# Moving TensorE's transposes between the shared products and the pairs of gates

## The chip, the core and the metric

The kernel runs on one core of one Trainium2 chip. The metric is the time of one execution on the device in microseconds (us); several executions are taken and their median is told. The profiles come from the hardware profiler. PE is TensorE's matmul, PEld its weight load, DVE is VectorE, ACT is ScalarE, POOL is GpSimd and SP is SyncE.

## The reference

The input `x` is 8 batches of 512 tokens of 256 features. Two residual blocks follow each other. The first runs a recurrence over the tokens (tanh of `x @ Wx + h @ Wh + b`), and then a long convolution of its states. The second turns the sum `x1` into gates, runs a gated recurrence by cumulative sums, and feeds a mixture of experts beside one expert that all tokens share:

```
forget, input = sigmoid(x1 @ W_f.T + b_f), sigmoid(x1 @ W_i.T + b_i)
total = forget + input + EPS
candidate = x1 @ W_h.T + b_h
log_cumprod = cumsum(log(forget / total + EPS), axis=1)
scaling = exp(log_cumprod[:, -1:] - shifted(log_cumprod))
hidden = cumsum(scaling * (input / total) * candidate) + exp(log_cumprod) * h0
logits = hidden @ router_w + router_b          # 16 experts, the two best
shared = (silu(hidden @ sw_gate) * (hidden @ sw_up)) @ sw_down
x = x1 + hidden + shared + (the two chosen experts' outputs, weighted)
```

## The kernel before

Each engine has its own program, written out by hand; engines meet by semaphores. An engine takes its instructions in the order in which they are written, so a wait of one holds all that is written behind it.

After the recurrence and the convolution comes the stage that this study is about. It works on four groups `p` = 0 to 3 of two batches each. A batch has two halves of 128 features, so a group has four tiles `n` of 128 features x 512 tokens. For one group the engines do the following.

- TensorE turns a batch of `x1` with 8 transposes (`x1_turned`, records under L613); ScalarE copies them out (`x1_out`, L901). It makes a tile's forget and input gates (`gate_pair`, L654) and its candidate (`candidate`, L654).
- ScalarE takes the sigmoid (`gates`, L909), the logarithms (L914, L915) and the exponentials (`exponentials`, L920 to L923). VectorE makes sums and scans between them (L1185 to L1198), and then the hidden state of each tile (`hidden`, L1205 to L1208).
- For the group before, `p - 1`, whose hidden states are ready: TensorE makes the router's logits (`logits`, L639), turns the hidden states of both batches (`hid_turned`, L628; ScalarE copies them out in `hid_out`, L929), makes the shared expert's first products of one batch in three thirds of the 352 hidden features (`shared_gate_up`, L704; ScalarE copies them out in `gate_up_out`, L938 and L939), and the ranks of the tokens in their experts (`ranks`, L648). VectorE reads the logits (`route_logits`, L1213 to L1216), picks the experts (`route_choice`, L1224 to L1234) and works out the rows that the tokens go to (`route_slots`, L1241 to L1260). GpSimd then scatters the hidden rows by those (L442).

PSUM has 8 banks. Transposes and logits use banks 6 and 7, the gates and the shared products 0 to 5. A transpose waits until ScalarE has emptied its bank. `hid_turned` of a group's first batch also waits until VectorE has read the logits out of bank 6 (`s_z`, counted up by L1216), and that of the second batch until ScalarE has copied out the first (`s_hev`, by L929).

ScalarE's order in a group is: four times `gates`, four times `logarithms`, `x1_out` of both batches, `gate_up_out` of third 0, `exponentials` of tiles 0 to 2, `gate_up_out` of third 1, `exponentials` of tile 3, `route_exponentials` (L932), `hid_out` of both batches, `gate_up_out` of third 2. VectorE's order is: gate sums and scans of four tiles, `hidden` of tile 0, `route_logits`, `hidden` of tile 1, `route_choice` (which waits for `route_exponentials`), `hidden` of tile 2, `route_slots` (which waits for `ranks` in its middle), `hidden` of tile 3.

In group 0 TensorE has no work of a group before; in group 3 it has no next batches to turn. After group 3 come `shared_down` (L731), the shared expert of the last batches and the 16 routed experts.

Of the kernel before, what the change touches and what calls it, by code (L numbers as in the profile page):

```python
# [14 lines left out]
B, S, D = 8, 512, 256  # L15
# [38 lines left out]
def build(nc, x_tok, x_steps, h0_rec, h0_gate, wx_d, wh_d, b_rec_d, a_bc_d, a_q_d, dt_bc_d, dt_q_d, c_q_d, d_k_d,  # L54
# [5 lines left out]
    with ExitStack() as ctx:  # L60
# [202 lines left out]
        def shared_banks(nf):  # L263

            if nf < 3 * AHEAD:
                return ((0, 1), (4, 5), (4, 5))[nf % 3]
            return nf % 2, 2 + nf % 2
# [205 lines left out]
        def _(pe):  # L473
# [132 lines left out]
            def x1_turned(b):  # L606
                for c in range(C):
                    if b == 6:
                        pe.wait_ge(*((s_hev, 3), (s_idx, 1))[c])
                    elif b >= 1:  # L610
                        pe.wait_ge(s_x1ev, 2 * (b - 1) + c + 1)
                    for tb in range(TB):
                        last = nc.tensor.transpose(ps[:, 6 + c, tb * P:(tb + 1) * P], xtok[:, 4 * b + tb, c * P:(c + 1) * P], ident[:])  # L613
                    last.then_inc(s_x1tr, 1)

            def hid_turned(b):
                pe.wait_ge(s_hid, 2 * b + 2)
                for c in range(C):
                    if b % 2 == 1:
                        pe.wait_ge(s_hev, 2 * (b - 1) + c + 1)  # L620
                    elif c == 0:
                        pe.wait_ge(s_z, b // 2 + 1)
                    elif b + 5 < B:
                        pe.wait_ge(s_x1ev, 2 * (b + 5) + 2)
                    else:
                        pe.wait_ge(s_idx, b // 2)
                    for tb in range(TB):
                        last = nc.tensor.transpose(ps[:, 6 + c, tb * P:(tb + 1) * P], hidT[:, c, 4 * b + tb, :], ident[:])  # L628
                    last.then_inc(s_htr, 1)

            def logits(g):
                if 2 * g + 5 < B:
                    pe.wait_ge(s_x1ev, 2 * (2 * g + 5) + 1)
                else:
                    pe.wait_ge(s_hev, 4 * g - 1)
                pe.wait_ge(s_hid, 4 * g + 4)
                for c in range(C):
                    for j in range(J):
                        last = nc.tensor.matmul(ps[Q * j:Q * j + Q, 6, 0:GR * Q].rearrange("p (r q) -> p r q", q=Q), rw[:, c],  # L639
                                                hidT[:, c, GR * g:GR * g + GR, Q * j:Q * j + Q], start=c == 0, stop=c == C - 1,  # L640
                                                skip_group_check=True, tile_position=(0, Q * j))
                last.then_inc(s_lg, 1)

            def ranks(g):
                pe.wait_ge(s_cnt, g + 1)
                pe.wait_ge(s_hev, 4 * g + 4)
                for h in range(2):
                    last = nc.tensor.matmul(ps[:, 7, h * GR * NE:(h + 1) * GR * NE], tri[:, h], rt[g][:, 9], start=True, stop=True)  # L648
                last.then_inc(s_rank, 1)

            def gate_sum(n, q):
                b, z = n // C, n % C
                for c in range(C):
                    last = nc.tensor.matmul(ps[:, gate_bank(n % NT, q), :], gw[:, q, c, z * P:(z + 1) * P], x1T[:, c, 4 * b:4 * b + 4, :].rearrange("p r t -> p (r t)"), start=c == 0, stop=c == C - 1)  # L654
                return last

            def gate_pair(n):
                t = n % NT
                pe.wait_ge(s_x1ev, 2 * (n // C) + 2)
                if t == 0 and n >= 2 * NT:  # L660
                    pe.wait_ge(s_gu, 3 * (n // NT - 2) + 1)
                elif t == 0 and n >= NT:
                    pe.wait_ge(s_fi, 2 * n)
                elif t == 2 and n >= 2 * NT:
                    pe.wait_ge(s_gu, 3 * (n // NT - 2) + 3)
                elif t == 3:
                    pe.wait_ge(s_fi, 2 * (n - 3) + 2)
                elif n >= NT:
                    pe.wait_ge(s_ic, n - t - NT + 2 * t)
                for q in range(2):  # L670
                    last = gate_sum(n, q)
                last.then_inc(s_fmm, 1)

            def candidate(n):
                t = n % NT
                pe.wait_ge(s_fi, 2 * (n - t) + (4 if t < 2 else 6))
                gate_sum(n, 2).then_inc(s_cmm, 1)
            def shared_gate_up(b, f):
                nf = 3 * b + f
                f0, fw = FT[f]  # L680
                if nf >= 3 * AHEAD + 2:
                    pe.wait_ge(s_sact, nf - 1)
                elif b == AHEAD:
                    pe.wait_ge(s_gu, 3 * (b - 1) + 1)
                    pe.wait_ge(s_ic, 2 * B - 2)
                elif f == 0:
                    if b == 0:
                        pe.wait_ge(s_sw, 48)
                    pe.wait_ge(s_fi, 8 * b + 16)
                elif f == 1:  # L690
                    pe.wait_ge(s_ic, 4 * b + 8)
                else:
                    pe.wait_ge(s_gu, 3 * b + 2)
                if b < EARLY and f == 0:
                    pe.wait_ge(s_hid, 2 * b + 2)
                if b >= EARLY and f == 0:
                    pe.wait_ge(s_swlo, 1)
                    pe.wait_ge(s_shlo, b - EARLY + 1)
                for of, bank in zip((gate_of, up_of), shared_banks(3 * b + f)):
                    for c in range(C):  # L700
                        parts = ((sw_hi, sh_hi), (sw_hi, sh_lo), (sw_lo, sh_hi)) if b >= EARLY else ((sw, None),)
                        for p, (w, h) in enumerate(parts):
                            v = h[b % 2][:, c] if h else hidT[:, c, 4 * b:4 * b + 4, :].rearrange("p r t -> p (r t)")
                            last = nc.tensor.matmul(ps[0:fw, bank, :], of(w)[:, c, f0:f0 + fw], v, start=c == 0 and p == 0, stop=c == C - 1 and p == len(parts) - 1)  # L704
                last.then_inc(s_smm, 1)
# [33 lines left out]
            for p in range(B // 2):  # L739
                gate_pair(NT * p + 2)  # L740
                gate_pair(NT * p + 3)
                for t in range(NT):
                    candidate(NT * p + t)
                if p >= 1:
                    shared_gate_up(p - 1, 0)
                if p < B // 2 - 1:
                    x1_turned(2 * p + 2)
                    x1_turned(2 * p + 3)
                if p >= 1:
                    logits(p - 1)  # L750
                    shared_gate_up(p - 1, 1)
                if p < B // 2 - 1:
                    gate_pair(NT * p + 4)
                    gate_pair(NT * p + 5)
                if p >= 1:
                    hid_turned(2 * p - 2)
                    hid_turned(2 * p - 1)
                    shared_gate_up(p - 1, 2)
                if p == B // 2 - 1:
                    shared_gate_up(AHEAD, 0)  # L760
                    shared_gate_up(AHEAD, 1)
                if p >= 1:
                    ranks(p - 1)
# [724 lines left out]
```

## Time and profile before

| what | us |
|---|---|
| median of 3 executions | 1153.79 |
| lowest and highest | 1152.19, 1156.59 |
| the profiled execution | 1160.19 |
| its span, first to last instruction | 1158.4 |
| PE busy in the span | 1046.5 |
| DVE busy | 580.4 |
| ACT busy | 546.8 |

The profiled execution stands 6.4 us above the median. Its span is the time between the first and the last instruction, and 1.8 us of its time lie around it. Busy shares are means over stages with different limits; the stage of the gates begins about 622 us after the span's start and ends about 790.

### The profile page before, as it was taken

What the parts mean: (1) busy time and instruction counts of PE and PEld (TensorE: products, weight loads), DVE (VectorE), ACT (ScalarE), POOL (GpSimd) and SP (SyncE); (2) the same over time, 40 slices, a digit from 0 to 9 for tenths busy, and PEclk for the clock granted to TensorE, in tenths of its full rate; (3) what the DMA queues carried; (4) which work ended last, traced back from release to release, by engine and by line L of the source; (5) the groups of instructions that cost most, each with busy time, mean ns of one, the idle gap of its engine ahead of it and who ended that gap; (6) DMA issues with size and microseconds to landing.
All of it is one profiled execution on the core that took longest, in us unless ns stands there. A gap on an engine that the chain in (4) does not pass through costs nothing. (4 is left out here: it accounts for less than half of the span.)

```text
span 1158.4 us, 62531 instructions
## 1 busy us (share of the span) xinstructions
PE 1046.5 (90%) x26280; PEld 784.8 (68%) x26280; DVE 580.4 (50%) x1954; ACT 546.8 (47%) x1956; POOL 310.3 (27%) x308
## 2 busy tenths in 40 slices
PE   7999999999999999986688999988998999999993
PEld 4666656666666666656576444446888999999993
DVE  2233333333333333336475898978665645655640
ACT  2233333333333333337585777662344655665651
POOL 2111011111101111112240005437601455455455
PEclk9799999999999999999899999999999999999997
DMA  2112221122443333104761001103424666566543
GB/s 84 50 62 73 73 73 56 65 73 64 46 46 41 41 42 41 24 7 96 145 126 40 1 0 61 44 31 113 151 83 158 139 146 150 125 145 156 122 58 46
DMA packets 85349, 89.63 MB, mean 77 GB/s; under 512 B 8657, under 2 KB 71654, under 8 KB 85298
## 3 DMA queue, kind: packets, MB, share of 16 engines
q1 hardware_dynamic: 70706, 71.87, 25.1%
q0 software_dynamic: 14592, 17.10, 8.8%
q8 instruction: 31, 0.51, 0.2%
q14 instruction: 20, 0.16, 0.1%
HBM read 56.82 MB, written 33.96 MB: 78 GB/s over the span
## 5 line engine op out<-in xcount | busy, mean ns | idle before, releaser
L1129 DVE STREAM_TRANSPOSE tok<-zt 128x32 f32<-128x32 f32 x1024 | 159.6, 194 | 336.7 <-ACT zt L853 316.9
L853 ACT ACTIVATE zt<-ps 128x32 f32<-128x32 f32 x1024 | 146.1, 195 | 337.9 <-PE ps L517 337.9
L517 PE MATMUL ps<-wh,tok 128*8 128x64 f32 x8192 | 212.8, 222 | 40.9
L497 PE MATMUL ps<-wx,xst 128*8 128x64 f32 x8320 | 218.8, 222 | 2.8 <-issue 2.7
L517 PEld LDWEIGHTS ps<-wh,tok 128*8 128x8 f32 x8192 | 118.5, 88 | 121.0 <-DVE tok L1129 107.0
L500 PE MATMUL ps<-brow,tri 1*8 1x64 f32 x4160 | 154.3, 218 | 2.0 <-issue 2.0
L461 POOL DMA_INDIRECT out<-arena,dest x80 | 127.6, 1595 | 102.1 <-ACT arena L1012 79.9
L497 PEld LDWEIGHTS ps<-wx,xst 128*8 128x8 f32 x8320 | 145.9, 91 | 6.6 <-issue 4.4
L789 PE MATMUL ps<-xgT_hi,ew_hi 128*128 128x320 f32 (+1 forms) x384 | 118.8, 309 | 3.7 <-DVE spare L1271 1.6
L789 PE MATMUL ps<-xgT_hi,ew_lo 128*128 128x320 f32 (+1 forms) x384 | 119.0, 310 | 0.0
L789 PE MATMUL ps<-xgT_lo,ew_hi 128*128 128x320 f32 (+1 forms) x384 | 118.2, 308 | 0.0
L500 PEld LDWEIGHTS ps<-brow,tri 1*8 1x8 f32 x4160 | 58.1, 82 | 61.8 <-issue 5.1
L1373 DVE TENSOR_TENSOR mid<-mid,ps 128x320 f32<-128x320 f32 (+1 forms) x96 | 46.6, 486 | 101.7 <-ACT mid L1027 99.7
L416 POOL TENSOR_TENSOR big<-tok,zero 128x128 f32 x64 | 29.1, 454 | 236.4 <-DVE tok L1129 236.4
L395 POOL TENSOR_TENSOR arena<-dta_q,iota_t 128x512 f32<-128x512 f32 x33 | 34.3, 1039 | 209.1 <-PE ps L487 208.1
L654 PE MATMUL ps<-mid,gw 128*128 128x512 f32 x192 | 85.5, 603 | 2.4 <-ACT mid L939 1.6
L442 POOL DMA_INDIRECT slots_in<-tok,arena x64 | 73.7, 1152 | 23.7 <-issue 17.1
L1027 ACT ACTIVATE mid<-ps 128x320 f32<-128x320 f32 (+1 forms) x96 | 41.8, 435 | 71.0 <-PE ps L789 71.0
L789 PEld LDWEIGHTS ps<-xgT_hi,ew_hi 128*128 128x128 f32 (+1 forms) x384 | 68.7, 179 | 4.5 <-DVE spare L1271 1.9
L803 PE MATMUL ps<-ew_hi,eact_hi 128*128 128x256 f32 (+1 forms) x240 | 71.6, 298 | 0.0
L654 PEld LDWEIGHTS ps<-mid,gw 128*128 128x128 f32 x192 | 36.7, 194 | 47.6 <-issue 46.3
L789 PEld LDWEIGHTS ps<-xgT_lo,ew_hi 128*128 128x128 f32 (+1 forms) x384 | 68.8, 179 | 0.0
(206 smaller groups left out, 1759.1 us busy)
## 6 DMA issues: line engine op xcount, KB each, us to landing
ring<-k_pad SPq DMA_DIRECT2D x64, 256.0 KB, 6.4
slots_in<-mid SPq DMA_DIRECT2D x16, 645.0 KB, 3.3
mid<-slots_in SPq DMA_DIRECT2D x16, 645.0 KB, 4.2
arena<-in_ex_down SPq DMA_DIRECT2D x16, 384.0 KB, 3.2
arena<-in_ex_gate SPq DMA_DIRECT2D x16, 352.0 KB, 4.6
arena<-in_ex_up SPq DMA_DIRECT2D x16, 352.0 KB, 5.9
xst<-in_x_steps SPq DMA_DIRECT2D x66, 64.0 KB, 1.8
xtok<-in_x_tok SPq DMA_DIRECT2D x16, 256.0 KB, 2.7
```

Of the source, the lines that this page charges most:

```text
L442: pool.indirect_dma_start(out=slots_in[:, :], out_offset=bass.IndirectOffsetOnAxis(ap=idx[:, k, r:r + 1], axis=0), in_=hid_tok[:, r, :], i ...
L461: pool.indirect_dma_start(out=out[:, :], out_offset=bass.IndirectOffsetOnAxis(ap=dest[:, z, t:t + 1], axis=0), in_=yo[:, z, t], in_offset= ...
L497: nc.tensor.matmul(sums_at(bank, t)[Q * j:Q * j + B], xst[:, bank, k, t], wx[:, k, j * W:(j + 1) * W], start=t < 2 and k == 0, stop=False, ...
L500: last = nc.tensor.matmul(sums_at(bank, t)[Q * j:Q * j + B], tri[0:1, 1, 0:B], brow[:, j * W:(j + 1) * W], start=False, stop=False, skip_g ...
L517: last = nc.tensor.matmul(sums_at(bank, t)[Q * j:Q * j + B], hring[:, (n - 1) % (2 * G), k, 0:B], wh[:, k, j * W:(j + 1) * W], start=False ...
L654: last = nc.tensor.matmul(ps[:, gate_bank(n % NT, q), :], gw[:, q, c, z * P:(z + 1) * P], x1T[:, c, 4 * b:4 * b + 4, :].rearrange("p r t - ...
L789: last = nc.tensor.matmul(ps[0:fw, 2 * h + m % 2, 0:HALF], of(w)[:, c, f0:f0 + fw], v[:, c, hf * HALF:(hf + 1) * HALF], start=c == 0 and p ...
L803: last = nc.tensor.matmul(ps[:, 4 + (z + t) % 2, 0:D], a[0:fw, f, t * P:(t + 1) * P], down_of(w)[0:fw, f], start=f == 0 and p == 0, stop=f ...
L853: nc.scalar.activation(zt[:, n % 2, half], sums_at(n // G, n % G)[:, half], ACT.Tanh).then_inc(s_zt, 1)
L1027: nc.scalar.activation(esil[0:fw, m % 2], ps[0:fw, m % 2, 0:HALF], ACT.Silu).then_inc(s_esil, 1)
L1129: nc.vector.transpose(hring[:, n, k], zt[:, n % 2, k * Q:(k + 1) * Q]).then_inc(s_h, 1)
L1373: nc.vector.tensor_tensor(eprod[0:fw, m % 2], esil[0:fw, m % 2], ps[0:fw, 2 + m % 2, 0:HALF], ALU.mult).then_inc(s_eact, 1)
```

## The change

Only the order of TensorE's instructions within groups 1, 2 and 3 is changed. All engines do the same instructions as before, each instruction has the same waits, and the other engines' orders are untouched. In groups 1 and 2, the first batch of the next group is turned ahead of third 0 of the shared products and the second batch behind it; the first pair of gates of the next group stands ahead of third 1, and third 1 stands between the two batches of hidden states that are turned; the second pair comes behind them. In group 3 the only move is that third 1 goes from ahead of the hidden states to between their two batches.

```diff
@@ -741,20 +741,23 @@
                 gate_pair(NT * p + 3)
                 for t in range(NT):
                     candidate(NT * p + t)
+                if p < B // 2 - 1:
+                    x1_turned(2 * p + 2)
                 if p >= 1:
                     shared_gate_up(p - 1, 0)
                 if p < B // 2 - 1:
-                    x1_turned(2 * p + 2)
                     x1_turned(2 * p + 3)
                 if p >= 1:
                     logits(p - 1)
-                    shared_gate_up(p - 1, 1)
                 if p < B // 2 - 1:
                     gate_pair(NT * p + 4)
+                if p >= 1:
+                    hid_turned(2 * p - 2)
+                    shared_gate_up(p - 1, 1)
+                    hid_turned(2 * p - 1)
+                if p < B // 2 - 1:
                     gate_pair(NT * p + 5)
                 if p >= 1:
-                    hid_turned(2 * p - 2)
-                    hid_turned(2 * p - 1)
                     shared_gate_up(p - 1, 2)
                 if p == B // 2 - 1:
                     shared_gate_up(AHEAD, 0)
```

## Rows read from the trace of the kernel before

**Rows 1.** Stretches: length, busy us (and count) by engine, granted clock, DMA share, GB/s.

```profile
672.47:697.25 24.78, 23.00 (x93) 11.63 (x92) 22.38 (x42) 15.47 (x32) 0.00 (x0) 1.00 0.00 0
900.00:1000.00 100.00, 100.00 (x744) 99.65 (x743) 56.48 (x106) 61.33 (x135) 49.81 (x41) 1.00 0.63 140
```

**Rows 2.** Timeline of PE in group 1: start, us, line, form, idle before and releaser.

```profile
677.25 1.14 PE L613 MATMUL ps<-ident,xtok 128*128 128x128 f32 x8 [0.31 <-ACT mid L901]
678.65 1.07 PE L639 MATMUL ps<-big,rw 128*32 128x256 f32 x16 [0.26 <-ACT mid L901]
679.65 3.70 PE L704 MATMUL ps<-big,arena 128*128 128x512 f32 x8
683.19 7.03 PE L654 MATMUL ps<-mid,gw 128*128 128x512 f32 x16
690.05 1.04 PE L628 MATMUL ps<-ident,big 128*128 128x128 f32 x8
691.49 1.07 PE L628 MATMUL ps<-ident,big 128*128 128x128 f32 x8 [0.40 <-ACT tok L929]
692.40 3.60 PE L704 MATMUL ps<-big,arena 128*96 128x512 f32 x8
695.83 0.61 PE L648 MATMUL ps<-tok,tri 128*128 128x128 f32 x4
697.25 13.97 PE L654 MATMUL ps<-mid,gw 128*128 128x512 f32 x32 [0.81 <-ACT mid L939]
```

**Rows 3.** Timeline of ACT in group 1.

```profile
679.46 0.61 ACT L939 ACTIVATE mid<-ps 128x512 f32<-128x512 f32 x1
...
686.02 0.62 ACT L920 ACTIVATE arena<-arena 128x512 f32<-128x512 f32 x1
...
687.24 0.30 ACT L932 ACTIVATE tok<-tok 128x128 f32<-128x128 f32 x1
690.75 1.09 ACT L929 ACTIVATE tok<-ps 128x512 f32<-128x512 f32 x2 [3.21 <-PE ps L628]
...
696.03 0.59 ACT L938 ACTIVATE mid<-ps 96x512 f32<-96x512 f32 x1 [2.72 <-PE ps L704]
696.52 0.58 ACT L939 ACTIVATE mid<-ps 96x512 f32<-96x512 f32 x1
```

**Rows 4.** Timeline of DVE in group 1.

```profile
682.04 0.69 DVE L1205 TENSOR_TENSOR arena<-arena 128x512 f32<-128x512 f32 x1 [0.37 <-ACT arena L920]
...
685.81 0.29 DVE L1216 TENSOR_TENSOR tok<-tok 128x128 f32<-128x128 f32 x1
...
688.67 0.28 DVE L1224 TENSOR_REDUCE tok<-tok 128x8 f32<-128x128 f32 x1
...
696.54 0.29 DVE L1250 COPY arena<-ps 128x128 f32<-128x128 f32 x1 [1.11 <-PE ps L648]
```

**Rows 5.** Timelines of group 3, PE, then ACT, then DVE.

```profile
754.18 3.70 PE L704 MATMUL ps<-big,arena 128*128 128x512 f32 x8
760.58 1.06 PE L628 MATMUL ps<-ident,big 128*128 128x128 f32 x8 [2.69 <-DVE tok L1216]
762.48 1.75 PE L628 MATMUL ps<-ident,big 128*128 128x128 f32 x8 [0.84 <-ACT tok L929]
...
768.70 0.59 ACT L938 ACTIVATE wx<-ps 96x512 f32<-96x512 f32 x1 [3.78 <-PE ps L704]
...
760.14 0.29 DVE L1216 TENSOR_TENSOR tok<-tok 128x128 f32<-128x128 f32 x1
```

**Rows 6.** A stretch within group 3; then PE's timeline at the stage's start.

```profile
764.00:766.10 2.10, 2.10 (x5) 0.87 (x4) 1.86 (x8) 0.66 (x2) 1.39 (x2) 0.50 0.13 46
...
626.17 5.38 PE L654 MATMUL ps<-mid,gw 128*128 128x512 f32 x8 [0.82 <-ACT mid L901]
```

**Rows 7.** Timeline of PE behind group 3.

```profile
782.90 1.07 PE L639 MATMUL ps<-big,rw 128*32 128x256 f32 x16 [1.73 <-DVE big L1208]
785.81 5.46 PE L731 MATMUL ps<-arena,mid 128*128 128x256 f32 x24 [1.84 <-DVE mid L1265]
```

## The prediction

> **What bounds the kernel now.** I read the table of stretches first, because busy shares over the whole span mix stages. In group 1, from the start of third 0 to the first pair of the next group, TensorE is busy for 23.00 of 24.78 us, VectorE for 22.38 and ScalarE for 15.47 [rows 1]. So TensorE sets the pace, VectorE is close behind, and the two meet several times in a group. Much later, among the routed experts, TensorE is busy for all of 100 us [rows 1]: nothing there can give back what this stage loses.
>
> Then I read TensorE's timeline of that group for its idle time. There are four gaps: 0.31 us before the second batch is turned and 0.26 us before the logits, both for ScalarE's copy of the turned `x1`; 0.40 us before the second batch of hidden states is turned, for ScalarE's `hid_out`; and 0.81 us at the next group's pair, for the copy of third 2 [rows 2]. Group 2 repeats the pattern. The change can at best hide the first and the third of these, in two groups, and the 0.84 us of the third kind in group 3 [rows 5]: 2 x (0.31 + 0.40) + 0.84 = 2.3 us.
>
> Last I read ScalarE and VectorE over the same time, to learn when they are ready for each moved piece. The reader is to see there that before the change the hidden states are turned at 690.05, late enough that VectorE's last operation of `route_logits` (685.81) is long done, and that ScalarE has got through third 1's copies, the last tile's exponentials and `route_exponentials` (687.24) and idles 3.21 us for the transposes [rows 2 to 4]. That slack is what the old order bought.
>
> **The change part by part.** No instruction is added or removed on any engine, no DMA and no queue of SP or POOL is touched; only waits move. I follow group 1.
>
> *Turning of `x1`.* A turned batch without a wait takes 0.91 us to the next piece (691.49 to 692.40), with the 0.40 us wait 1.44, so a wait costs 0.13 more than its idle time [rows 2]. With third 0 between the batches the 0.31 us wait goes: everything from the second batch on comes 0.31 + 0.13 = 0.44 us sooner. That third's ScalarE copies stay behind both `x1_out` in ScalarE's order, so they come 0.44 sooner too. The 0.26 us at the logits stays, as the logits still come straight behind the second batch.
>
> *First pair.* It now comes straight behind the logits and writes banks 0 and 1, out of which ScalarE must copy third 0. The second of those copies would begin at 679.46 - 0.44 = 679.02 [rows 3]. At the end of the group a pair starts 0.73 us after such a copy begins (696.52 to 697.25) [rows 2, 3], so the pair starts at 679.75. The logits end at 679.65 - 0.44 = 679.21, so TensorE idles 0.54 us and the 0.44 us are gone. A pair takes (690.05 - 683.19) / 2 = 3.43 us [rows 2]: it ends at 683.18.
>
> *First batch of hidden states.* It waits until VectorE has read the logits from bank 6. VectorE's `hidden` ahead of that waits for ScalarE's first exponential by 0.37 us [rows 4], which comes 0.44 us sooner, so I give it the whole 0.44: L1216 starts at 685.37 instead of 685.81 [rows 4]. TensorE resumes 0.44 us after it (760.14 to 760.58) [rows 5], at 685.81. It was ready at 683.18, so it idles 2.63 us. Before, that time was covered by third 1 and the second pair, 2 x 3.43 us. Third 1 then starts at 685.81 + 0.91 = 686.72.
>
> *Second batch of hidden states.* This is the costly move. It waits for ScalarE's copy of the first batch, and in ScalarE's order that copy stands behind the copies of third 1, which TensorE has only just made. What is queued there: ScalarE starts 3.63 us after a third starts (692.40 to 696.03); two copies take 2 x 0.49 (696.03 to 696.52); the last tile's exponentials 1.22 (686.02 to 687.24); `route_exponentials` 0.30; and TensorE's turning starts 0.74 after the copy of the first batch does (690.75 to 691.49) [rows 2, 3]. That is 6.87 us after third 1 starts, where a third takes 3.43 (692.40 to 695.83) [rows 2]. TensorE idles 3.44 us. The turning starts at 693.59, the second pair at 694.50, third 2 at 697.93 and the ranks at 701.36, against 695.83 [rows 2]: **5.5 us later**. The pair that could have covered this wait stands behind it.
>
> *Who else is late.* VectorE's `route_choice` waits for `route_exponentials`: about 692.85 instead of 688.67 [rows 3, 4]. From there to its wait for the ranks it works 695.43 - 688.67 = 6.76 us (696.54 less 1.11) [rows 4], so it arrives at 699.6 and waits on, as the ranks come 5.5 us late. So VectorE does not run ahead: its sums for the next group, the scatter and the next group's pairs all start 5.5 us late, and group 2 adds the same again.
>
> *Group 3.* There is no pair. The first batch's turning still starts at 760.58, when VectorE is done, but TensorE has waited since the logits ended at 754.18, 6.4 us instead of 2.69 [rows 5]. Third 1 starts at 761.49, the second batch 6.87 later at 768.36, third 2 at 769.27, and its copy at 772.90 against 768.70 [rows 5]: **4.2 us later**. Behind that copy ScalarE's silus, VectorE's products and the last hidden tile follow in order.
>
> *Clock.* After group 3's waits of 2.69 and 0.84 us, with only transposes between, the granted clock reads 0.50, which is 1.2 GHz [rows 5, 6]. The price of such a fall I read at the stage's start, where a pair after a like stretch took 5.38 us by its record [rows 6] against 3.60 for the same shape (7.03 for two, less 3.43) [rows 2]: 1.8 us. Of 1.73 and 1.84 us behind the stage, with logits between, the logits took 1.07 us as in group 1 [rows 2, 7], so the clock had not fallen there. The new waits (2.63 twice, 3.44 three times, 6.4 once, each with transposes behind) lie between and beyond these. The 6.4 us wait surely brings a fall: 1.8 us. It has to be added because the 772.90 above is reckoned at full clock, while the 768.70 holds a fall. Of the other five I take one, 1.8 us, with none and all five, 0 and 9 us, as the ends. The Trainium skill, in Perfetto Trace Analysis, section Matmul Optimizations, says that the matmul engine scales its power with its use and so wants matmuls back to back in batches. By that rule each new gap is a risk of its own, and the sum would lie at the end with five, some 26 us.
>
> **Sum:** 5.5 + 5.5 + 4.2 + 1.8 + 1.8 = 18.8 us. Against the profiled execution that is 1160.2 + 18.8 = 1179.0 us; it stands 6.4 us above the median, so the median forecast is 1153.8 + 18.8 = **1172.6 us**. A measurement of this kernel can tell about 0.5%, 5.8 us, from no change.
>
> **Rivals.**
> - *Clock falls after nearly every wait*: 15.2 + 6 x 1.8 = 26.0, so 1179.8 us. For it: the 2.69 us wait did it. Against it: the 1.73 us ahead of the logits at 782.90 did not [rows 7]. Chance 0.17.
> - *Part is swallowed behind the stage*: TensorE waits 1.73 + 1.84 = 3.57 us for VectorE at the next logits and second `shared_down` [rows 7]. If VectorE were late by less than TensorE, and no extra clock fell, 15.2 - 3.6 = 11.6 remain: 1165.4 us. Against it: VectorE waits for the ranks in each group and is late by as much. Chance 0.13.
> - *Not slower: the moved pieces only hide copies.* If ScalarE and VectorE were ready at each turned batch, only the 2.3 us of waits above would go: 1151.5 us, within 0.5%. This decides at two points: L1216 would have to end 2.6 us sooner than 685.8, and the first `hid_out` would have to come ahead of third 1's copies in ScalarE's order. The first would need VectorE's scans to be shorter, the second another ScalarE program. Chance 0.09, with 0.02 of it for more than 0.5% faster by an effect I do not see. The Trainium skill, in Perfetto Trace Analysis, section Matmuls, says that independent matmul groups should rotate through PSUM banks so that the copying out of one overlaps the matmuls of the next. That is this rival's mechanism; the rows bear it out for third 0 between the `x1` batches, and speak against it for third 1, whose own copy stands ahead of the one waited for.
>
> **How the numbers follow.** The forecast has 0.61 and the rivals 0.17, 0.13 and 0.09. The range reaches from the swallowed case to the case of all falls: 1165 to 1180 us, and leaves out the last rival and some spread. The first three are slower by over 0.5%: 0.91; the same 0.07; faster 0.02.
>
> **What would show it.** In the new profile TensorE should wait, in groups 1 and 2, about 0.5 us at the first pair for the copy of third 0, 2.6 us at the first batch of hidden states for L1216, and 3.4 us at the second for L929; in group 3, 6.4 and 3.4 us. `route_choice` should wait over 4 us for ScalarE, and group 2 should begin 5.5 us late, at the same length before it. The forecast is wrong if the L929 waits are short, if VectorE comes on time at the ranks, or if the granted clock reads 0.5 in more or fewer places.

## The result, and the profile after

The changed kernel takes 1174.19 us, median of 10 executions, against 1154.52 us of 10 executions of the kernel before: 1.0153 times as long, with a 95% interval from 1.0128 to 1.0178. That is 17.7 us by the ratio and 19.7 us by the medians; 18.8 us was forecast, and 1172.6 us, with a range of 1165 to 1180. The ratio leaves out two executions of the changed kernel in a slower state, 1183.91 and 1187.67 us, and the medians hold them.

The profiled execution of the changed kernel took 1179.03 us, with a span of 1177.1. It reached the first transposes of the gates' stage at 615.27 us, the kernel before at 624.26, with the same instructions ahead of it. So whole spans of two profiles are not compared in what follows, but stretches of the stage: group 1 from the end of its candidates to the third pair of gates of group 2, which is the first pair behind group 1's ranks; group 2 likewise; and group 3 from the end of its candidates to the last logits. Line numbers of TensorE's code up to L731 are the same; those of ScalarE and VectorE are 3 higher, and a few more in the experiments (L1216 is L1219 in the changed kernel and L1221 in most experiments, L929 is L932 and L934).

The stretches of the changed kernel come first, with the columns of [rows 1]. The first answers to the first row there; the last lies within it, behind the second wait.

```profile
664.69:698.05 33.36, 26.14 (x93) 13.35 (x92) 22.38 (x42) 15.46 (x32) 0.00 (x0) 0.90 0.00 0
711.86:745.39 33.53, 26.36 (x94) 13.08 (x92) 19.93 (x39) 14.89 (x31) 10.02 (x10) 0.90 0.11 40
759.19:799.74 40.55, 29.32 (x102) 15.88 (x101) 26.62 (x55) 23.05 (x40) 12.01 (x13) 0.87 0.08 28
688.00:690.00 2.00, 2.00 (x6) 0.97 (x5) 1.79 (x8) 1.09 (x2) 0.00 (x0) 0.50 0.00 0
```

Group 1 took 24.78 us before and takes 33.36. VectorE and ScalarE did the same work in it (22.38 and 15.46 us busy), so nothing became dearer there: TensorE waits, and part of the time its clock is at 0.50, 1.2 GHz.

TensorE's timeline of the changed kernel, in group 1 and then in group 3 and behind it, answers to [rows 2, 5, 7]:

```profile
665.56 3.60 PE L704 MATMUL ps<-big,arena 128*128 128x512 f32 x8
669.00 1.04 PE L613 MATMUL ps<-ident,xtok 128*128 128x128 f32 x8
670.34 1.07 PE L639 MATMUL ps<-big,rw 128*32 128x256 f32 x16 [0.31 <-ACT mid L904]
671.90 3.67 PE L654 MATMUL ps<-mid,gw 128*128 128x512 f32 x8 [0.49 <-ACT mid L942]
678.02 1.94 PE L628 MATMUL ps<-ident,big 128*128 128x128 f32 x8 [2.44 <-DVE tok L1219]
679.75 4.25 PE L704 MATMUL ps<-big,arena 128*128 128x512 f32 x8
687.17 1.28 PE L628 MATMUL ps<-ident,big 128*128 128x128 f32 x8 [3.17 <-ACT tok L932]
688.24 5.12 PE L654 MATMUL ps<-mid,gw 128*128 128x512 f32 x8
693.20 3.60 PE L704 MATMUL ps<-big,arena 128*96 128x512 f32 x8
696.63 0.61 PE L648 MATMUL ps<-tok,tri 128*128 128x128 f32 x4
698.05 13.97 PE L654 MATMUL ps<-mid,gw 128*128 128x512 f32 x32 [0.81 <-ACT mid L942]
...
770.12 1.94 PE L628 MATMUL ps<-ident,big 128*128 128x128 f32 x8 [6.33 <-DVE tok L1219]
771.85 4.28 PE L704 MATMUL ps<-big,arena 128*128 128x512 f32 x8
779.30 1.25 PE L628 MATMUL ps<-ident,big 128*128 128x128 f32 x8 [3.17 <-ACT tok L932]
...
799.74 1.07 PE L639 MATMUL ps<-big,rw 128*32 128x256 f32 x16 [1.74 <-DVE big L1211]
802.64 7.14 PE L731 MATMUL ps<-arena,mid 128*128 128x256 f32 x24 [1.84 <-DVE mid L1268]
```

ScalarE in group 1, which answers to [rows 3]:

```profile
684.04 0.60 ACT L941 ACTIVATE mid<-ps 128x512 f32<-128x512 f32 x1 [7.19 <-PE ps L704]
...
686.23 0.30 ACT L935 ACTIVATE tok<-tok 128x128 f32<-128x128 f32 x1
686.43 1.08 ACT L932 ACTIVATE tok<-ps 128x512 f32<-128x512 f32 x2
```

VectorE in group 1, which answers to [rows 4]:

```profile
677.58 0.29 DVE L1219 TENSOR_TENSOR tok<-tok 128x128 f32<-128x128 f32 x1
...
686.57 0.28 DVE L1227 TENSOR_REDUCE tok<-tok 128x8 f32<-128x128 f32 x1 [6.05 <-ACT tok L935]
697.35 0.29 DVE L1253 COPY arena<-ps 128x128 f32<-128x128 f32 x1 [4.01 <-PE ps L648]
```

The reader is to see a chain that goes around three engines. TensorE waits 2.44 us for VectorE's L1219, makes third 1, and then waits 3.17 us for ScalarE's copy of the first batch (L932). ScalarE itself had idled 7.19 us for third 1 before it could copy it, do the last exponentials and `route_exponentials` (L935), and only then copy the batch. VectorE idles 6.05 us for L935 and 4.01 us for the ranks, so it does not get ahead.

### The profile page after: what moved, and what is told of

The parts are those of the page before. It is cut to its first block and busy times, and to the rows that moved or that the text cites. A ratio compares the mean times of both kernels' runs of the same rounds, so it can differ in the third digit from the quotient of the medians.

```text
span 1177.1 us, 62531 instructions
## 1 busy us (share of the span) xinstructions
PE 1056.9 (90%) x26280; PEld 791.0 (67%) x26280; DVE 580.7 (49%) x1954; ACT 547.1 (46%) x1956; POOL 308.0 (26%) x308
## 5 line engine op out<-in xcount | busy, mean ns | idle before, releaser
L654 PE MATMUL ps<-mid,gw 128*128 128x512 f32 x192 | 90.4, 629 | 3.4 <-ACT mid L942 2.6
```

## The experiments

All lengths are from the profiles, in us; "falls" counts the stretches behind a wait in these groups in which the granted clock fell from 1.00 to 0.50.

| kernel | group 1 | group 2 | group 3 | sum | falls |
|---|---|---|---|---|---|
| before | 24.78 | 24.79 | 33.24 | 82.81 | 1 |
| changed | 33.36 | 33.53 | 40.55 | 107.44 | 6 |
| changed, another execution | 31.90 | 30.14 | 40.12 | 102.16 | 2 |
| changed, waits filled | 30.20 | 30.14 | 37.33 | 97.67 | 0 |
| x1 part alone | 24.26 | 24.26 | 32.25 | 80.77 | 1 |
| hidden part alone | 32.34 | 32.34 | 40.64 | 105.32 | 4 |
| changed, ScalarE's order too | 26.85 | 26.78 | 37.00 | 90.63 | 1 |
| second pair covers | 26.85 | 28.39 | 41.65 | 96.89 | 3 |
| pair between | 23.66 | 23.66 | 34.45 | 81.77 | 1 |
| pair between, waits filled | 23.66 | 23.67 | 31.57 | 78.90 | 0 |

**The x1 part alone.** Against the kernel before:

```diff
+                if p < B // 2 - 1:
+                    x1_turned(2 * p + 2)
                 if p >= 1:
                     shared_gate_up(p - 1, 0)
                 if p < B // 2 - 1:
-                    x1_turned(2 * p + 2)
                     x1_turned(2 * p + 3)
```

> Only the turning of x1 is split around third 0; the pairs, third 1 and the hidden states stand as before the change. My theory: the 0.31 us wait goes in two groups, 0.44 us each, and no new wait comes, so about 0.9 us less than before, which no timing here can tell from no change; the profile shows no wait ahead of the second turned batch. Rival, that splitting the x1 batches bears part of the loss (ScalarE's x1_out of the second batch comes behind third 0 and makes the exponentials late): 3 us or more above before.

The ratio to the kernel before is 0.9974 (0.9936 to 1.0012): no change that the timing can tell. TensorE's timeline shows that the second batch comes without a wait and the logits keep theirs:

```profile
671.62 3.60 PE L704 MATMUL ps<-big,arena 128*128 128x512 f32 x8
675.05 1.04 PE L613 MATMUL ps<-ident,xtok 128*128 128x128 f32 x8
676.40 1.07 PE L639 MATMUL ps<-big,rw 128*32 128x256 f32 x16 [0.31 <-ACT mid L906]
```

Groups 1 and 2 are 0.52 and 0.53 us shorter, as against 0.44. Group 3, whose order of TensorE is that of before, is 1.0 us shorter: its one fall of the clock cost less in this execution. This half of the change is a small gain by its profile.

**The hidden part alone.** Against the changed kernel:

```diff
-                if p < B // 2 - 1:
-                    x1_turned(2 * p + 2)
                 if p >= 1:
                     shared_gate_up(p - 1, 0)
                 if p < B // 2 - 1:
+                    x1_turned(2 * p + 2)
                     x1_turned(2 * p + 3)
```

> Only the other half of the change: x1 is turned as before, the first pair comes behind the logits, third 1 stands between the two batches of hidden states and the second pair behind them. My theory: all of the loss is here, and the 0.44 us of the x1 part are lost as well in two groups, so about 20 us above before (1154.5 + 20), within 1 to 2 us of the changed kernel; waits of 2.5 us for VectorE's L1216 counterpart and 3.2 us for hid_out in groups 1 and 2. Rival, that the x1 part bears the loss: near before.

The ratio is 1.0181 (1.0106 to 1.0256). All of the loss is in this half: the rival is out. In group 1 the two waits are those of the changed kernel:

```profile
676.38 1.43 PE L628 MATMUL ps<-ident,big 128*128 128x128 f32 x8 [2.38 <-DVE tok L1221]
677.60 4.97 PE L704 MATMUL ps<-big,arena 128*128 128x512 f32 x8
685.74 1.07 PE L628 MATMUL ps<-ident,big 128*128 128x128 f32 x8 [3.17 <-ACT tok L934]
```

**ScalarE's order.** Against the changed kernel, only ScalarE's program differs:

```diff
                     if t == 2 and p >= 1:
+                        route_exponentials(p - 1)
+                        hid_out(2 * p - 2)
                         gate_up_out(p - 1, 1)
                 if p >= 1:
-                    route_exponentials(p - 1)
-                    hid_out(2 * p - 2)
                     hid_out(2 * p - 1)
```

> TensorE's order as changed; on ScalarE route_exponentials and hid_out of the first batch are moved ahead of third 1's copies. My theory: the 3.2 us waits come from ScalarE's order and go, so groups 1 and 2 are late by 2.1 us each and group 3 by 1.2, 5.4 us in all, and up to 5.4 us more where the clock falls after the three waits for VectorE that stay: 1160 to 1165 us. Rival, that third 1 between two turned batches costs by itself, whatever ScalarE's order: the 3.2 us waits stay and the time is 1172 us or more.

The ratio is 1.0076 (1.0038 to 1.0114), half of the changed kernel's loss. In group 1 the wait for VectorE stays and the one for ScalarE is gone:

```profile
680.96 1.06 PE L628 MATMUL ps<-ident,big 128*128 128x128 f32 x8 [2.46 <-DVE tok L1221]
681.86 3.60 PE L704 MATMUL ps<-big,arena 128*128 128x512 f32 x8
685.29 1.04 PE L628 MATMUL ps<-ident,big 128*128 128x128 f32 x8
```

Groups 1 and 2 are 2.07 and 1.99 us longer than before, where 2.1 was expected. So the 3.17 us waits come from what stands ahead of `hid_out` in ScalarE's order, not from third 1 standing between two batches. Group 3 is 3.8 us longer than before: the 6.3 us wait for VectorE stays there and the clock falls behind it.

**The waits filled.** Against the changed kernel; the products write a bank that is free at that time and that nobody reads before it is written anew:

```diff
+            def busy(count, p):
+                pe.wait_ge(s_ic, NT * p + 2)
+                for _ in range(count):
+                    nc.tensor.matmul(ps[:, 2, :], zero16[:, 0:P], zero16[:, 0:512], start=True, stop=True)
...
                 if p >= 1:
+                    busy(10 if p < B // 2 - 1 else 27, p)
                     hid_turned(2 * p - 2)
                     shared_gate_up(p - 1, 1)
+                    busy(13, p)
                     hid_turned(2 * p - 1)
```

> The changed kernel with products of zeros put into the waits ahead of the hidden states (10 and 13 of 512 columns in groups 1 and 2, 27 and 13 in group 3, some 0.22 us each; they are written to a bank that nobody reads). They fill the waits and lengthen none. My theory: the waits of 15.2 us stay and the clock's falls, which the changed kernel's profile shows behind every wait, go: the granted clock reads 1.00 through the three groups, and the time is about 1154.5 + 15.2 = 1170 us, 4 us under the changed kernel's median. Rival, that the slow stretches lie in cover and cost nothing: the same time as the changed kernel, 1174 us.

The stretches of the three groups, in the columns of [rows 1]:

```profile
666.75:696.95 30.20, 27.88 (x115) 13.70 (x115) 22.40 (x42) 15.36 (x32) 0.00 (x0) 1.00 0.00 1
710.76:740.90 30.14, 27.88 (x116) 13.70 (x115) 19.94 (x39) 14.89 (x31) 9.93 (x10) 1.00 0.13 45
754.71:792.04 37.33, 34.63 (x139) 17.96 (x140) 26.62 (x55) 22.93 (x40) 12.02 (x13) 1.00 0.09 31
```

The granted clock is 1.00 throughout, and the groups are 5.42, 5.35 and 4.09 us longer than before, 14.9 us in all. The last of these is net of the fall that the kernel before has in its own group 3: beside the same order of TensorE in group 3 with that fall filled away, 31.57 us in the last experiment, the waits of group 3 cost 5.8 us. The six falls of the changed kernel's profile cost the rest, 107.44 - 97.67 = 9.8 us or 1.6 us each; so the slow stretches are not hidden behind other waits. The timing cannot show it: the median of 1173.14 us stands beside 1157.82 of the kernel before among the same executions, and the ratio, 1.0141 (1.0080 to 1.0202), overlaps with that of the changed kernel.

**The changed kernel again.** No edit.

> The changed kernel as it is, profiled in another execution. My theory: the six waits are the same to 0.1 us, as they follow from the engines' orders, but how many of them bring a fall of the clock differs between executions (six in the first profile; the median, 17 to 20 us above before, asks for two or three behind waits of 15 us), so the three groups together are 15 to 25 us longer than before. Rival, that every such wait always brings a fall: the same 24.6 us.

It took 1170.38 us, beside 1154.82 of the kernel before, one execution each. The waits in group 1 are the same to 0.02 us, but the clock fell only behind the first of them, and in group 2 behind none; the last two rows are of group 2:

```profile
676.12 1.29 PE L628 MATMUL ps<-ident,big 128*128 128x128 f32 x8 [2.46 <-DVE tok L1219]
677.20 5.11 PE L704 MATMUL ps<-big,arena 128*128 128x512 f32 x8
685.47 1.07 PE L628 MATMUL ps<-ident,big 128*128 128x128 f32 x8 [3.17 <-ACT tok L932]
686.38 3.60 PE L654 MATMUL ps<-mid,gw 128*128 128x512 f32 x8
...
722.66 3.60 PE L704 MATMUL ps<-big,arena 128*128 128x512 f32 x8
729.43 1.06 PE L628 MATMUL ps<-ident,big 128*128 128x128 f32 x8 [3.17 <-ACT tok L932]
```

The three groups are 19.4 us longer than before, with two falls. The rival that each wait always brings one is out.

**The second pair covers.** Against the changed kernel:

```diff
                     shared_gate_up(p - 1, 1)
-                    hid_turned(2 * p - 1)
                 if p < B // 2 - 1:
                     gate_pair(NT * p + 5)
+                if p >= 1:
+                    hid_turned(2 * p - 1)
```

> The changed order, but the second pair of gates stands ahead of the second batch of hidden states instead of behind it, in groups 1 and 2 (group 3 has no pair and is as in the changed kernel). My theory: the pair's 3.43 us cover the 3.2 us in which ScalarE gets through third 1's copies, so that wait is gone in groups 1 and 2 and each is about 2.1 us longer than before at full clock (26.9 us from the first turned batch to the next group's pair, against 24.8 before and 30.2 with the wait); group 3 stays 4.1 us longer; in all 8 to 13 us above before with the clock's falls. Rival, that the hidden states' second batch is late for another cause, such as VectorE: the wait moves but stays, and groups 1 and 2 are as long as in the changed kernel.

In groups 1 and 2 the second wait is gone. Group 1 is 26.85 us long, as expected; group 2 is 1.5 us longer than that, with a fall behind its first wait. The rows are TensorE's of group 1 and of the first wait of group 3, then VectorE's of groups 2 and 3:

```profile
678.71 1.06 PE L628 MATMUL ps<-ident,big 128*128 128x128 f32 x8 [2.46 <-DVE tok L1221]
679.61 3.60 PE L704 MATMUL ps<-big,arena 128*128 128x512 f32 x8
683.04 3.60 PE L654 MATMUL ps<-mid,gw 128*128 128x512 f32 x8
686.48 1.04 PE L628 MATMUL ps<-ident,big 128*128 128x128 f32 x8
...
760.04 1.94 PE L628 MATMUL ps<-ident,big 128*128 128x128 f32 x8 [7.22 <-DVE tok L1221]
...
727.99 0.29 DVE L1229 TENSOR_REDUCE tok<-tok 128x8 f32<-128x128 f32 x1 [6.18 <-ACT tok L937]
...
759.60 0.29 DVE L1221 TENSOR_TENSOR tok<-tok 128x128 f32<-128x128 f32 x1
```

The ratio is 1.0143 (1.0099 to 1.0188), 14.7 us by the medians, above the 8 to 13 us that were expected. The largest part of it is in group 3, 8.4 us longer than before where 4.1 at full clock was expected: its first wait is 7.22 us instead of 6.3, and the clock falls behind both of its waits. The wait is for VectorE, which in group 2 had idled 6.18 us for `route_exponentials` (L937) and shows no idle time from there to L1221 of group 3; the cover helps TensorE and not VectorE, so VectorE is now the later of the two. That its lag of group 2 is what comes out in group 3 is read from these rows and was not tried by itself. The expectation had taken group 3 as in the changed kernel.

**The pair between.** An order that takes up the useful half of the idea. Against the kernel before, beside the x1 part:

```diff
                 if p < B // 2 - 1:
                     gate_pair(NT * p + 4)
-                    gate_pair(NT * p + 5)
                 if p >= 1:
                     hid_turned(2 * p - 2)
+                if p < B // 2 - 1:
+                    gate_pair(NT * p + 5)
+                if p >= 1:
                     hid_turned(2 * p - 1)
```

> An order that hides copies without a new wait: x1 split around third 0 as in the change, third 1 and the first pair as before the change, and the second pair between the two batches of hidden states. My theory: by then ScalarE is through third 1's copies and VectorE has read the logits, so both the 0.31 and the 0.40 us waits go in groups 1 and 2 and none comes: each is about 0.45 + 0.5 us shorter than before (23.8 us against 24.8), 2 us in all, too little for the timing to tell. Rival, that turning the first batch 3.4 us sooner runs into VectorE's reading of the logits: a wait of up to 2 us there and no gain.

Neither batch of hidden states waits:

```profile
677.00 3.70 PE L704 MATMUL ps<-big,arena 128*128 128x512 f32 x8
680.54 3.60 PE L654 MATMUL ps<-mid,gw 128*128 128x512 f32 x8
683.97 1.04 PE L628 MATMUL ps<-ident,big 128*128 128x128 f32 x8
684.85 3.60 PE L654 MATMUL ps<-mid,gw 128*128 128x512 f32 x8
688.28 1.04 PE L628 MATMUL ps<-ident,big 128*128 128x128 f32 x8
```

Groups 1 and 2 are 1.1 us shorter each. The ratio is 0.9983 (0.9956 to 1.0010): the timing cannot tell it from no change, as expected.

**The pair between, waits filled.** To the order above, against the clock's falls that the kernel before has already:

```diff
+            busy(9)
             pe.wait_ge(s_x1, NCH + 2)
             x1_turned(0)
+            busy(3)
             gate_pair(0)
...
+                if p == B // 2 - 1:
+                    busy_late(11)
                 if p >= 1:
                     hid_turned(2 * p - 2)
...
+                if p == B // 2 - 1:
+                    busy_late(3)
                 if p >= 1:
                     hid_turned(2 * p - 1)
```

> The order of the pair between, and products of zeros in the three waits of the kernel before behind which the clock fell: 9 ahead of the stage's first transposes, 3 behind them, 11 ahead of group 3's hidden states and 3 between its two batches, 512 columns each. My theory: the clock stays at 1.00 there, the stage's first pair takes 3.6 us instead of 5.4 and group 3 is some 1.5 us shorter, so with the order's 2 us about 5 us less than before (0.4%, at the limit of what the timing can tell). Rival, that products of zeros do not hold the clock, or lengthen the waits they stand in: no gain, or a loss of 1 to 2 us.

The stretch at the stage's start, and the three groups:

```profile
620.33:629.00 8.67, 8.21 (x38) 4.30 (x36) 2.34 (x8) 1.97 (x4) 0.00 (x0) 1.00 0.39 129
669.25:692.91 23.66, 22.54 (x93) 11.64 (x92) 22.32 (x42) 15.26 (x32) 0.00 (x0) 1.00 0.00 0
706.72:730.39 23.67, 22.55 (x94) 11.65 (x92) 19.86 (x39) 14.77 (x31) 11.16 (x10) 1.00 0.16 57
744.19:775.76 31.57, 29.33 (x115) 15.53 (x114) 26.55 (x55) 22.82 (x40) 12.00 (x13) 1.00 0.10 36
```

The clock reads 1.00 in all four, and the groups are 3.9 us shorter than before. The stage's first pair takes 3.70 us, where it took 5.38 [rows 6]; but it takes 3.70 us as well in two profiles that fill nothing there, the hidden part alone and the changed kernel again, so that at this place the products of zeros are not shown to be the cause. The ratio is 0.9975 (0.9949 to 1.0000). So this is the shortest of the orders in the stage, by its profile; that the whole kernel is faster than before lies at the edge of what the timing shows.

## Why the prediction was right, and where it missed

*The second batch of hidden states behind third 1* was the costly move, as forecast. The wait was to be 3.44 us and is 3.17. Much of this difference is a way of counting: the forecast subtracts the 3.43 us that a third takes to the next piece, the profile its record of 3.60 us. From start to start, 6.87 us was forecast, and the changed kernel's second profile has 729.43 - 722.66 = 6.77 in group 2, where the clock did not fall. The two experiments that take its cause away in different manners, by ScalarE's order and by a pair of gates as cover, both take the wait away in groups 1 and 2.

*The first batch and VectorE's logits.* 2.63 us was forecast, 2.44 and 2.39 measured; in group 3, 6.4 was forecast and 6.33 measured. *The first pair* was to wait 0.54 us and waits 0.49. *The x1 part* was to give 0.44 us and gives 0.52.

*The waits' sum* was 5.5 + 5.5 + 4.2 = 15.2 us. With the clock held, 5.42 + 5.35 + 4.09 = 14.9 us are measured. The forecast's last term, like the measured one, is taken against a group 3 of the kernel before that holds a fall.

*VectorE late by as much as TensorE, so nothing is swallowed.* The wait at the last logits is 1.74 us after the change, where it was 1.73 [rows 7]; the rival in which the later waits shrink is out.

*Not slower.* The rival by which the moved pieces only hide copies fails at the two points named: L1219 and `hid_out` both come after TensorE does. The Trainium skill, in Perfetto Trace Analysis, section Matmuls, says that the copying out of one group of matmuls should overlap the next group's matmuls. The trace agrees for the x1 part and for the pair between (0.52 and 1.1 us a group); it does not for third 1, whose own copy stands ahead in the copying engine's program.

*The clock* is the step that missed, in its count. Two falls of 1.8 us were forecast. The price was near on the mean, 1.6 us a fall over six; but the first profile has six in the groups. That execution is the rival in which the clock falls after nearly every wait, which had 0.17; 26.0 us were reckoned for it, and 24.6 were found. By the prediction's own sign, a clock at 0.5 in more places, the forecast failed in that execution. The other profiled execution has two falls, as forecast, and 19.4 us. The medians, 17.7 to 19.7 us, lie near the latter. That the sum came out within 2 us of the median thus rests on the waits, which were read well, and, by luck, on a number of falls that differs between executions and could not be read from one profile.

The argument against that rival has the same fault. It took the waits of 1.73 and 1.84 us behind the stage, where the clock had not fallen [rows 7], for what such waits do. In seven of the ten profiles the clock did fall behind the second of them, and the `shared_down` there takes 7.1 to 8.6 us instead of 5.46. The x1 part alone (8.58) and the pair between (8.02) are among them, so this fall does not come from the change, though the changed kernel's first profile has it (7.14). The Trainium skill, in Perfetto Trace Analysis, section Matmul Optimizations, wants matmuls back to back because the engine's power follows its use. The trace agrees, with the granted clock at 0.50 behind the waits of 2.4 and 3.2 us; but only behind some of them.

## What to carry to other kernels

Before work is put between two transposes to hide a copy, look up in the copying engine's program what stands ahead of that copy: if it is the copy of the very work that was put there, the wait grows by that whole round trip. Cover must come from work whose results no one needs before the copy waited for, as the pair of gates here. And a wait on TensorE may cost more than its idle time, as the clock can fall behind it.

## What the runs showed of the hardware

- The same wait of 2.4 us brought a fall of the clock in one execution and none in another of the same program; so did the wait of 3.17 us. Each fall in the first profile cost 1.6 us on the mean; single ones in the second cost 1.7 us in group 1 (31.90 - 30.20) and 2.8 us behind the 6.3 us wait (40.12 - 37.33). One fall in group 3 in TensorE's order of before cost 0.7, 1.7 and 2.9 us in three profiles (32.25, 33.24 and 34.45 against 31.57).
- Products of zeros (bf16, 512 columns, some 0.23 us each) that fill a wait lengthened no wait, and the granted clock read 1.00 in all ten places where they were put. That the products held it is shown best behind the waits of 6.3 to 7.2 us and behind group 3's waits of 2.69 and 0.84 us in TensorE's order of before: without them the clock fell there in all five and all three profiles. At the other places it fell in some profiles without them and in some not, and one profile with them cannot tell.
- The profiled executions reach the gates' stage between 615 and 624 us after the span's start with the same instructions of every engine ahead of it; only the pair between with its waits filled has nine products of zeros more there. That is 9 us, half of what the change costs. The four kernels with third 1 ahead of the hidden states reach it at 622 to 624 us, the six with third 1 between them at 615 to 619. Whether this is chance or follows from the order was not tried, so the cost of the change in the stage, 19.4 and 24.6 us, is shown, and how much of that reaches the whole time stays open by some us.
